# Attention over 3x3 neighbourhoods of pixel blocks: fill TensorE's waits at the end with transposes of the identity, and give VectorE the last copies

## What was changed

TensorE transposes the identity into the unused `kq_bank` 24 times ahead of `transposes(63, 0)` and 12 times ahead of `transposes(63, 1)`. VectorE, instead of ScalarE, copies the half tiles of quads 62 and 63, in two instructions each, behind `keep_pt(J - 1, 1)`. In step J = 64 VectorE runs `keep_pt(63, 0)` ahead of `split_o(30)` instead of behind it.

```diff
+WAIT_WARM = (24, 12)
...
                     if J + side < ALL_QUADS:
                         scores(J + side, 1 - side)
+                    if J == ALL_QUADS:
+                        for m in range(WAIT_WARM[side]):
+                            nc.tensor.transpose(kq_bank[:, 0:PARTS], ident[:], ident[:])
                     if 0 <= J - 1 < ALL_QUADS:
                         transposes(J - 1, side)
...
                 for i in range(4):
                     if J < ALL_QUADS:
                         exps(J, i)
-                    if i == 3 and 0 <= J - 1 < ALL_QUADS:
+                    if i == 3 and 0 <= J - 1 < ALL_QUADS - 2:
                         keep_pt_halves(J - 1)
...
+            def keep_pt_halves(J):
+
+                dve.wait_ge(t_made, at(J * 2 + 2))
+                dve.wait_ge(pt_act, at(J))
+                for parts, places in ((slice(0, HALF), PT_LEFT), (slice(HALF, PARTS), PT_RIGHT)):
+                    first, second = (pt_place(J, place) for place in places)
+                    ins = nc.vector.tensor_copy(
+                        pt_sb[parts, first:second + 1:second - first].rearrange("p s r h q -> p s (r h q)"),
+                        th_bank[parts].rearrange("p (s c) -> p s c", s=2))
+                ins.then_inc(pt_act, 1)
...
+                if J == ALL_QUADS:
+                    keep_pt(J - 1, 0)
                 if J % 2 == 0 and J >= 4:
                     split_o(J // 2 - 2)
-                if 0 <= J - 1 < ALL_QUADS:
+                if 0 <= J - 1 < ALL_QUADS - 1:
                     keep_pt(J - 1, 0)
...
                 if 0 <= J - 1 < ALL_QUADS:
                     keep_pt(J - 1, 1)
+                if ALL_QUADS - 2 <= J - 1 < ALL_QUADS:
+                    keep_pt_halves(J - 1)
```

## The program it belongs to

```python
def _L0_conv_ref(x, w_in, b_in, w_out, b_out, pce):
    xt = jnp.swapaxes(x, 1, 3)
    xt = xt.reshape(Bx, hb, BS, vb, BS, din).transpose(0, 1, 3, 2, 4, 5)
    proj = xt @ w_in.T + b_in
    q = proj[..., :NH * DH]
    kv = proj[..., NH * DH:]
    # kv of the 3x3 neighbouring blocks, zeros outside: 144 keys for 16 queries
    ...
    scores = jnp.einsum('bhvnqd,bhvnkd->bhvnqk', q, k) * scale + amask
    attn = jax.nn.softmax(scores, axis=-1)
    out = jnp.einsum('bhvnqk,bhvnkd->bhvnqd', attn, v)
    ...
    out = out @ w_out.T + b_out
    ...

x = x + _L0_conv_ref(_gn(x), w_in, b_in, w_out, b_out, pce)   # _gn: 32 groups, eps 1e-5
```

## The kernel as it stood

| | |
|---|---|
| time, median of 3 runs | 855.05 us (853.53 to 856.03) |
| the profiled execution | 857.73 us |
| its span on the slowest core (core 2) | 855.9 us |
| spans of the 8 cores | 847.3 to 855.9 us |
| busy on core 2: PE, DVE, ACT, POOL | 727.2, 709.2, 699.7, 636.5 us |
| granted TensorE clock, core 2 / die 0 / die 1 | 0.994 / 0.998 / 0.999 |
| granted clock on core 2, 843 to 845 us | 1.00 |
| 845 to 846.5 us | 0.67 |
| 846.5 to 848 us | 0.50 |
| 849 to 850 us | 1.00 |

### One profiled run, no edit

One profiled execution on the slowest core, in us unless ns is written; L12 is line 12 of the kernel. 1 busy time (PEld: TensorE's weight loads), 2 busy tenths in 40 slices (PEclk: granted clock), 3 DMA queues, 4 the chain that ended last, 5 costly groups with the idle time before them and its releaser, 6 DMA issues.

```text
span 855.9 us, 43193 instructions; the slowest of 8 cores (847.3 to 855.9 us)
## 1 busy us (share of the span) xinstructions
PE 727.2 (85%) x16600; PEld 598.2 (70%) x16600; DVE 709.2 (83%) x3304; ACT 699.7 (82%) x2658; POOL 636.5 (74%) x1706
## 2 busy tenths in 40 slices
PE   0000079999999899999999999999999999999996
PEld 0000067888878788888888788788888888888875
DVE  5677968888888788888888888788888888888884
ACT  0000018899899799999999999999999999999995
POOL 6150015766778688888988888888888888888883
PEclk9999999999999999999999999999999999999999
DMA  8999955224323232333233323332333233223101
GB/s 257 321 330 333 322 155 165 57 60 116 105 51 108 86 101 56 102 101 100 56 102 103 101 57 101 92 101 52 105 102 90 65 105 102 53 53 92 30 17 51
DMA packets 44588, 97.45 MB, mean 114 GB/s; under 512 B 10208, under 2 KB 29152, under 8 KB 41312
## 3 DMA queue, kind: packets, MB, share of 16 engines
q1 hardware_dynamic: 42528, 94.54, 37.6%
q10 hardware_dynamic: 1856, 0.15, 0.2%
HBM read 52.18 MB, written 8.39 MB: 71 GB/s over the span
## 4 chain that ended last, share of the span: by engine, by line
PE 80%; issue 9%; DMA 3%; ACT 2%; ACTq 2%; POOL 2%; DVE 1%; POOLq 0%; DVEq 0%
PE s_bank L399 19%; PE t_bank L419 17%; PE o_bank L447 15%; PE kq_bank L349 12%; PE th_bank L419 6%; PE v_bank L374 6%; PE y_bank L459 5%; ACTq L501 2%; DMA bias_raw<-pce_d 2%; ACT probs L543 1%; POOL bias_all L610 1%; DMA bias_raw<-bias_raw 1%; ACT pt_sb L551 1%; DVE probs L752 0%; DVE o_parts L772 0%
## 5 line engine op out<-in xcount | busy, mean ns | idle before, releaser
L649 POOL TENSOR_SCALAR probs<-probs,inv_sum 128x144 f32<-128x144 f32 x1024 | 374.7, 385 | 95.1 <-DVE inv_sum L761 95.1
L543 ACT ACTIVATE probs<-probs,minus_max 128x144 f32<-128x144 f32 x1024 | 410.0, 408 | 0.5 <-DVE minus_max L752 0.4
L752 DVE CUSTOM_DVE_ANT_0 probs<-s_bank,bias_all 128x144 f32<-128x144 f32 x1024 | 253.2, 302 | 69.1 <-PE s_bank L399 66.5
L638 POOL TENSOR_TENSOR q_diag<-q_all,head_mask 128x128 f32<-128x128 f32 x512 | 200.8, 423 | 22.7 <-ACT q_all L532 22.7
L419 PE MATMUL t_bank<-ident,probs 128*128 128x128 f32 x1024 | 209.9, 287 | 5.9 <-DVE pt_sb L768 2.5
L543 ACT ACTIVATION_READ_ACCUMULATOR probs<-probs,minus_max 128x1 f32 x1024 | 199.0, 194 | 0.0
L399 PE MATMUL s_bank<-k_all,q_diag 64*32 64x144 f32 x8192 | 187.2, 289 | 7.1 <-issue 3.1
L768 DVE COPY pt_sb<-t_bank 128x512 f32<-128x512 f32 x256 | 174.9, 683 | 3.2 <-PE t_bank L419 3.2
L419 PEld LDWEIGHTS t_bank<-ident,probs 128*128 128x128 f32 x1024 | 115.8, 141 | 64.4 <-issue 48.7
L551 ACT ACTIVATE pt_sb<-th_bank 64x512 f32<-64x512 f32 x256 | 151.0, 590 | 10.0 <-PE t_bank L419 8.3
L399 PEld LDWEIGHTS s_bank<-k_all,q_diag 64*32 64x32 f32 x8192 | 110.4, 106 | 51.0 <-issue 29.6
(11 more groups left out here) (57 smaller groups left out, 691.3 us busy)
## 6 DMA issues: line engine op xcount, KB each, us to landing
k_all<-x_image_d SPq DMA_DIRECT2D x64, 512.0 KB, 11.4
v_all<-v_stage SPq DMA_DIRECT2D x288, 64.0 KB, 2.1
v_all<-v_all SPq DMA_DIRECT2D x98, 128.0 KB, 2.5
x_band<-x_d SPq DMA_DIRECT2D x9, 1024.0 KB, 5.8
y_strip<-x_own_d SPq DMA_DIRECT2D x8, 1024.0 KB, 6.3
out_d<-y_strip SPq DMA_DIRECT2D x7, 1024.0 KB, 5.1
v_all<-v_all SPq DMA_DIRECT2D x14, 160.0 KB, 2.7
out_d<-y_strip SPq DMA_DIRECT2D x1, 768.0 KB, 3.9
```

Of the source, the lines that this page charges most:

```text
L543: nc.scalar.activation(w, w, ACT.Exp, bias=minus_max[:, J % 2, n:n + 1], scale=-1.0, accum_out=row_sum[:, J % 2, n:n + 1]).then_inc(exp_do ...
L638: ins = nc.gpsimd.tensor_tensor(q_diag[:, J % 2, g, r].rearrange("p i (h q) -> p h i q", h=2), q.unsqueeze(1).to_broadcast([PARTS, 2, 4, QB]),
L649: nc.gpsimd.tensor_scalar(w, w, inv_sum[:, J % 2, n:n + 1], 1.0, ALU.mult, ALU.mult).then_inc(normed, 1)
L752: nc.vector.tensor_tensor_reduce(out=window(J % 2, i, r), in0=s_bank[r][:, WIN_KEYS * (i % 2):WIN_KEYS * (i % 2 + 1)].rearrange("p (c k) - ...
```

## Timing with the edit

New time over old: 1.0027, so close to no change.

The changed kernel took 856.77 us (median of 7 runs, 855.62 to 859.07) against 854.16 us for the kernel before on the same chip (7 runs). The ratio is 1.0027, with a 95% interval of 1.0015 to 1.0040: slower by about 2.3 us, and by 1.3 to 3.4 us at the ends of the interval. Single disturbed runs (907.75 us of the kernel before here, 927.75 us of it and 873.68 us of a changed one in the experiments) are no part of the ratios.

A forecast was written before the change was run, and what follows sets the result against it. The prediction took only the last 15 us to act, bound by TensorE's overfilled queue, then VectorE's three copies in a row. Losses of 1.7 us (fallen clock) and 2.7 us (full clock) were taken as 2.3, giving 857.3 us, range 855.5 to 859.0.

The forecast's parts named there:

- The overfilled queue: TensorE's end: 24 and 12 identity transposes at 0.111 us each overfill its waits; last six real ones end at 848.2 us.
- VectorE's copies in a row: Before the last weighing: one full and two half copies on VectorE, 3 x 0.683 = 2.05 us; ScalarE's two took 1.2.
- What is hidden: Behind the overfilled TensorE queue at the end: the awaited copy and VectorE's later release of quad 62's half tiles cost nothing.
- The two cases of the clock: Last weighing: core 2, fallen to 0.50, loses 2.0 - 0.3 = 1.7 us; a full-clock core loses 2.7 us.
- The rival that would have made the kernel faster: End: transposes fit the waits, slowest core regains clock, about 0.9 us, 854.1 us; no chance of its own given.
- The time: Whole kernel: 2.3 us more, 857.3 us; chances 0.07 faster by over 0.3%, 0.55 within, 0.38 slower.

## Review

### Why the prediction was right

The main cause of the slowdown is that 24 and 12 transposes of the identity take 2.77 and 1.31 us of TensorE's in-order queue where its waits were only about 0.8 and 1.3 us long; the real transposes stand behind them. By themselves they lengthened the end piece (from the third-last residual addition to the last) from 13.65 to 15.52 us, 1.87 of the 2.66 us that the whole change adds on a full-clock core. That agrees with the count: 36 x 0.109 us of transposes, less 0.81 and 1.26 us of waits, is 1.85 us. The remaining 0.79 us are VectorE's two half copies in a row with its full one, where ScalarE had worked beside it; with VectorE's part alone that stretch took 0.78 us more.

- **The overfilled queue: held.** The prediction priced a transpose of the identity at 0.111 us and had the last six real ones end 5.4 us after the weighing ahead of them. The chain of waits of the changed kernel shows 846.65 - 841.25 = 5.40 us. With doubled numbers the piece grew by another 3.93 us, 0.109 us for each; with 7 and 8 in place of 24 and 12 it was 13.65 us, as before.
- **VectorE's copies in a row: held.** The prediction took 3 x 0.683 = 2.05 us, with a copy of 64 partitions as dear as one of 128. Measured: 684 ns for both, and 2.04 us from the first copy (846.67) to the last weighing (848.71). The weighing began 7.46 us after the end of the one ahead (848.71 - 841.25), as forecast (850.25 - 842.79). The Trainium skill, page "VectorE: DVE Perf Modes", section "Why PSUM operands drop a tier", says that an operand in PSUM leaves float32 at the plain rate of the engine, since PSUM has a single read port for VectorE. The trace has nothing against it: both kinds of copy, 512 elements in each partition, took 684 ns.
- **What is hidden: held.** The prediction had two things cost nothing behind the overfilled queue: VectorE's emptying of `t_bank` before the last six transposes, and its half copies of quad 62, later than ScalarE's had been. In the changed kernel that emptying ran from 844.71 to 845.40 us, and the transposes of the identity held TensorE until 845.98. The half copies of quad 62 also hold up the reciprocals and GpSimd's products, which the prediction did not name. With VectorE's part alone this showed as 0.20 us, with GpSimd as releaser of the last transposes; in the full change it costs nothing, as the products are done at 844.00 us.
- **The two cases of the clock: sizes held, the reason not shown.** The prediction had a core that had fallen to 0.50 lose 1.7 us and a full-clock core 2.7 us; measured 1.70 and 2.66 us. (It had the full-clock core begin its last weighing 0.65 us earlier; counted from the third-last residual addition it was 9.85 us on core 2 and 9.23 on core 1, so 0.62.) It put the difference down to clock given back by the filled waits. In the changed kernel all eight cores indeed kept 1.00 here. But VectorE's part alone, with the waits open, also kept 1.00 on all eight in this piece, and only two of eight cores had fallen in the one profile before. So open waits do not always bring a fall, and no run shows that the filling prevents it.
- **The rival that would have made the kernel faster: did not occur.** It had the transposes of the identity fit into the waits on cores that reach the end with later data, and only clock be given back. Early or late to get there, every core had the same 16.30 to 16.32 us. Here the waits are set by the order of work at the end and not by when a core arrives. Where the transposes did fit, with 7 and 8 of them, the piece stayed at the 13.65 us of a full-clock core, and the kernel at 0.9991 of the time before, with 1 inside the interval (0.9978 to 1.0004).
- **The time.** Forecast 857.3 us, measured 856.77, and within 0.3% of the kernel before, the outcome that the prediction held likeliest. That both differences read 2.3 us is partly luck: the prediction picked 2.3 between its two cases of 1.7 and 2.7 us without counting how many cores lose their clock. It was set on 855.05 us; the kernel before, run more often, had 854.16 us. The ratio gives 0.0027 x 854.16 = 2.3 us. The part of the change that the end piece shows, 2.66 us, lies inside the interval of the ratio (1.3 to 3.4 us).

The Trainium skill, page "TensorE: Matmul & The Clock Gate", section "Part 4: PE-mode transpose", says that the raised clock does not engage for transposes because they do not count as TensorE activity in the same way. The runs differ: with 48 and 24 transposes of the identity TensorE did nothing but transposes from 840.06 to 849.2 us on the slowest core, and the granted clock was 1.00 throughout. So they hold the clock, and here the measurement decides. The start of the kernel before bears on whether they also raise it. There TensorE idled 15.89 us on core 2 and then ran 40 transposes of the identity with nothing between them. The numbers behind the count are the shortest, median and longest time in ns, and then come the starts:

```profile
L332 PE MATMUL t_bank<-ident x7: 421/421/421, 112.7 to 114.0; 128*128 128x128 f32 x7
L332 PE MATMUL t_bank<-ident x11: 272/273/273, 115.8 to 116.9; 128*128 128x128 f32 x11
```

One took 421 ns at first and 272 later. On the same core the real transposes of the end took 418 ns where the granted clock was 0.50, so these times look like the lower level and the higher. The granted clock reads 1.00 over that whole start, so the rise is read from the times and not from the clock's own record.

### What to carry to other kernels

Work that only keeps an engine busy is put into its queue in order, so it is free only as long as it ends before the next real instruction is released; measure that wait (here 0.8 and 1.3 us) and divide by the price of one instruction (0.11 us) before choosing a number, since each one above it is paid in full. Work moved off an engine that stands idle beside the chain onto the engine that is the chain was a loss here (0.99 us by itself): before such a move count the copies that will then run in a row. For a change at the very end of a kernel compare a fixed stretch of the trace on every core; on cores of equal clock it repeated to 0.02 us here, where the times of one kernel spread over more than the whole effect (855.62 to 859.07 us for the changed one).

### What was not expected of the hardware

- TensorE's granted clock stayed at 1.00 through 9 us of nothing but transposes, on each of the eight cores.
- Two of eight cores fell to 0.50 in the end piece of the kernel before, and none in the end pieces of the five other profiled executions, the one with open waits included. In the end piece such a fall cost 14.61 - 13.65 = 0.96 us. In the other five the clock, where it fell at the end at all, did so only behind the last residual addition: with VectorE's part alone, core 7 showed 0.62 between 846 and 848 us, when its last addition had started at 845.2 us (830.57 + 14.63).
